# A recommendation tower on one core: layer 1's bf16 products grouped, layer 2 with samples on partitions, layer 3 on VectorE, small loads first

## The chip, the core and the metric

The kernel runs on one core of one Trainium2 chip, as one launch. The metric is the device time of that launch in microseconds (us). Of the kernel before, the median of three runs is 263.16 us (262.48 to 264.62).

## What is computed

For 1024 samples, 26 table rows of 32 numbers each are looked up by id; two CIN layers multiply the fields pairwise and mix them by W1 (128 x 26 x 26) and W2 (128 x 128 x 26); the sums over the 32 numbers are z (256 values a sample); z and 16 dense values go through a three-layer MLP. All of it is fp32.

```python
def _cin_layer(x_prev, x0, W, b):
    return jnp.einsum('bik,bjk,hij->bhk', x_prev, x0, W) + b[None, :, None]
x1 = _cin_layer(e, e, W1, b1)               # e: 1024 x 26 x 32, the looked-up rows
x2 = _cin_layer(x1, e, W2, b2)
z = jnp.sum(jnp.concatenate([x1, x2], axis=1), axis=-1)
h = jnp.concatenate([z, dense_ctx], axis=1)
h = jnp.maximum(h @ W_top1 + b_top1, 0.0)   # 272 -> 512
h = jnp.maximum(h @ W_top2 + b_top2, 0.0)   # 512 -> 256
y = h @ W_top3                              # 256 -> 1
```

## The kernel before, in words

The 1024 samples are 8 tiles of 128. The sums over the 32 numbers are rewritten: per sample, moments (products of field pairs against fields) are formed on TensorE, and z is a matmul of the moments by weights that are worked out once at the start from W1 and W2. Each engine's program is written out by hand, in order; engines wait for one another by semaphores, and TensorE's results go through a ring of four PSUM banks (`ring`), filled in a fixed numbering (`half_fill`, `layer1_fill`; the `F_...` constants at the start) and drained by ScalarE in that order. `ring_bank(n)` makes TensorE wait until the fill four places earlier is drained.

The start: SyncE issues the loads in order (L304 to L321). TensorE keeps warm on the identity (L630), moves the ids of six tables onto rows (L640, L649), repeats the dense weight rows over five groups (L656), transposes the dense rows (L662), transposes W2 (L671) and symmetrised W1 (L675 to L677), forms the CIN weights (L682), picks the first rows (L705) and forms the cubic weights (L734 to L746). ScalarE drains each bank (L826) and, with `zero_blocks` (L832), zeroes two block buffers between drains. VectorE prepares dense parts, symmetrises W1 (lines at L372 and L375), builds one-hot matrices (L529), splits tables (L511) and folds weights, and then makes tile 0's products.

A tile k, from 1 on, on TensorE: `moments(k, 0)` (L720, six ring banks), `layer1(k-1)` (four banks: two bf16 matmuls of dense values L768, two fp32 matmuls of z, L771 and L773), `moments(k, 1)`, `layer2(k-1)` (L783), `pick_rows(k+1)` (L705: six tables of at most 1250 rows are looked up by one-hot matmuls; the first five go into the bank `hot_p`, the sixth into a free part of `h2_bank`), `sums(k)` (L754 to L758, z into `z_bank`), `layer3(k-1)` (L792). ScalarE: `diagonals_au` and `diagonals_t` (L861, L868, block diagonals that the moments need), z's copies (L894, L895), y's copy (L914), the drains of moments (L878 to L888) and of layer 1 with bias and ReLU (L901), and layer 2's with bias and ReLU (L907). VectorE, `make_tile(k)`: transposes of the gathered rows (L543), products of the first half (L552, L575, L375), `add_parts` (L536: the three bf16 parts of the picked rows are added up), transposes and products of the last ten fields, the second half, and `one_hot(k+1)`. GpSimd issues 20 gathers a tile (L364) into one of two buffers. A name as `emb_t<-rows_e` in a row is the tile written and the tile read. A matmul of fp32 values shows as two rows in the trace.

The lines that set the end of a tile on TensorE are these.

```python
for k in range(1, TILES):
    moments(k, 0)
    layer1(k - 1)
    moments(k, 1)
    layer2(k - 1)
    if k + 1 < TILES:
        pick_rows(k + 1)
    sums(k)
    layer3(k - 1)
layer1(TILES - 1)
layer2(TILES - 1)
layer3(TILES - 1)
```

Of the kernel before, what the change touches and what calls it, by code (L numbers as in the profile page):

```python
# [7 lines left out]
BF16 = mybir.dt.bfloat16  # L8
# [5 lines left out]
def build_tower(nc, dense, ids, tables, w_top1, b_top1, w_top2, b_top2, w_top3, w1, b1, w2, b2, out, gram_rows):  # L14
# [5 lines left out]
    P = 128  # L20
# [72 lines left out]
    with ExitStack() as ctx:  # L93
# [43 lines left out]
        wt3 = sb("wt3", [P, C2])  # L137
# [3 lines left out]
        acts = sb("acts", [P, C1 + C2, P])  # L141
        h1_sb, h2_sb = acts[:, 0:C1, :], acts[:, C1:C1 + C2, :]
        cross = acts[:].rearrange("p c b -> p (c b)")[:, 0:GT * N_AU]
        assert GT * N_AU <= (C1 + C2) * P
# [15 lines left out]
        y_sb = sb("y_sb", [1, 2, P])  # L160
# [3 lines left out]
        bias2 = sb("bias2", [P, C2])  # L164
# [8 lines left out]
        def picked_at(x):  # L173

            if x < NX - 1:
                return hot_p[:, x * PARTS * K:(x + 1) * PARTS * K]
            return h2_bank[:, (C2 + 1) * P:(C2 + 1) * P + PARTS * K]

# [6 lines left out]
        HIGH = 1  # L185

# [14 lines left out]


# [7 lines left out]
        y_out = [sem(f"y_out{slot}") for slot in range(2)]  # L210
# [8 lines left out]
        dense_parts, w_ready, w_left = sem("dense_parts"), sem("w_ready"), sem("w_left")  # L219

        w_repeated = sem("w_repeated")
        ring_full, z_full, h2_full, y_full = sem("ring_full"), sem("z_full"), sem("h2_full"), sem("y_full")
# [4 lines left out]
        z_ready, h2_ready, y_ready = sem("z_ready"), sem("h2_ready"), sem("y_ready")  # L227
# [12 lines left out]
        F_CIN_A, F_CIN_U, F_CW = F_CIN + GA // 2, F_CIN + GA, F_CIN + len(CIN)  # L240
        F_M0 = F_CW + -(-NV // 4)
        HALF = 6
        F_T1 = F_M0 + 2 * HALF
        PER_TILE = 2 * HALF + C1
# [5 lines left out]
        def layer1_fill(k):  # L250
            return F_T1 + k * PER_TILE + (HALF if k < TILES - 1 else 0)
# [21 lines left out]
        WARM_UP = (8, 2, 2, 10)  # L273
# [29 lines left out]
        def _(sp):  # L303
            sp.dma_start(ids_all[:], ids.rearrange("(t p) f -> p t f", p=P)).then_inc(ids_in, 16)  # L304
            sp.dma_start(w1_raw, w1.rearrange("h i j -> h (i j)")).then_inc(w1_in, 16)
# [3 lines left out]
            sp.dma_start(w_dense, w_top1[2 * P:2 * P + DC, :]).then_inc(w_dense_in, 16)  # L309
# [8 lines left out]
            with nc.allow_non_contiguous_dma(reason="small vectors onto the partitions"):  # L318
                sp.dma_start(wt3[:], w_top3.rearrange("(c p) a -> p (c a)", p=P)).then_inc(mlp_in, 16)
                sp.dma_start(bias1[:], b_top1.rearrange("(c p) -> p c", p=P)).then_inc(mlp_in, 16)  # L320
                sp.dma_start(bias2[:], b_top2.rearrange("(c p) -> p c", p=P)).then_inc(mlp_in, 16)  # L321
            rows = gram_rows.rearrange("i l b -> (i l) b")
            singles = rows[0:GT * T0, :].rearrange("(t s) b -> s t b", s=T0)
            def store(k):
                sp.wait_ge(y_ready, k + 1)
                sp.dma_start(out[batch(k), :].rearrange("b a -> a b"), y_sb[:, k % 2, :]).then_inc(y_out[k % 2], 16)

            sp.wait_ge(ids_out, 16)
            for k in range(TILES):
# [12 lines left out]
                if k:  # L342
                    store(k - 1)
            store(TILES - 1)
            for slot in range(2):
                sp.wait_ge(y_out[slot], TILES // 2 * 16)
# [23 lines left out]
        def _(dve):  # L370
# [6 lines left out]
            def dense_rows_parts():  # L377
# [3 lines left out]
                at = T0 * RW + R1  # L381
                dve.wait_ge(dense_in, 16)
                nc.vector.memset(view(cin, at + 9 * DC, [RW, TILES], [1, DC]), 0.0).then_inc(dense_parts, 1)
                nc.vector.tensor_tensor(left[0], words, upper_half(words, (1, TILES * DC)),
                                        ALU.subtract).then_inc(dense_parts, 1)
                copy(view(cin, at, [RW, TILES], [3 * DC, 3], [1, DC]),
# [4 lines left out]
                copy(view(cin, at + DC, [RW, TILES], [3 * DC, 3], [1, DC]),  # L391
                     upper_half(left[0], (DC, TILES), (0, 3), (1, DC)), dense_parts)
                dve.wait_ge(dense_parts, 4)
                copy(view(cin, at + 2 * DC, [RW, TILES], [3 * DC, 3], [1, DC]),
# [32 lines left out]
            dve.wait_ge(b_in, 32)  # L427
            for groups, n, f0, at in ((2, GA, 0, R_AA), (1, GT, T0, R_TT)):
# [8 lines left out]
            copy(view(w1_sym, R_ONE, [1, 1]), bias_in[:, 0:1], w1_ready)  # L437
# [3 lines left out]
                view(w1_raw, GA * NF, [1, GA], [NF, GA]), w1_ready)  # L441
# [178 lines left out]
            for k in range(1, TILES):  # L620
                make_tile(k)
                if k + 1 < TILES:
                    one_hot(k + 1)
# [361 lines left out]
```

## Time and profile before

| | |
|---|---|
| median of three runs | 263.16 us |
| profiled execution | 264.25 us, of which the span that the profile shows is 262.4 |
| TensorE, matmul | 255.4 us busy, 97% |
| VectorE | 201.6 us, 77% |
| ScalarE | 175.6 us, 67% |
| GpSimd | 159.3 us, 61% (160 gathers) |

Busy time is a mean over stages. Matmuls are pipelined and their ends are modelled, so the rows of TensorE overlap by some tenths of a us in the timeline; the chain of work that ended last lays them end to end. PE is TensorE, DVE VectorE, ACT ScalarE, POOL GpSimd, SPq the queue of SyncE.

### The profile page before, as it was taken

The page shows a single profiled execution, that of the slowest core. Times are in us where ns is not written, and L with a number is a line of the kernel's source. Part 1 is how long each engine was busy: PE and PEld are TensorE (multiplying, and loading weights), DVE is VectorE, ACT ScalarE, POOL GpSimd, SP SyncE. Part 2 cuts the span into 40 slices and gives each one's busy share as a digit, 9 for nine tenths or more (in the row PEclk, how much of TensorE's full clock was granted, in tenths as well). Part 3 has the DMA queues.
Part 4 walks back from the last instruction along what each step waited for, and adds up shares of the span by engine and source line. Part 5 has one row for each costly group of instructions (what it writes and reads, how often), then busy time and mean ns, then how long its engine had stood idle before and what let it go on. Part 6 is the DMA issues. An engine that isn't in the chain of part 4 may idle for free.

```text
span 262.4 us, 6389 instructions
## 1 busy us (share of the span) xinstructions
PE 255.4 (97%) x2622; PEld 248.0 (95%) x2622; DVE 201.6 (77%) x406; ACT 175.6 (67%) x403; POOL 159.3 (61%) x168
## 2 busy tenths in 40 slices
PE   7798999999999999999999999999999999999996
PEld 7488999999999999999999999999999999999995
DVE  6588799998999999949993999399939993950000
ACT  4387527989676866776677667766777677766513
POOL 4778887777777777777777777777777710000000
PEclk9679999999999999999999999999999999999999
DMA  7660000002600240014002500240024001000000
GB/s 229 184 164 16 8 13 15 17 11 48 149 13 15 50 63 13 15 38 77 15 13 38 74 16 16 38 73 13 16 41 73 15 5 23 4 3 0 16 12 0
DMA packets 18171, 10.77 MB, mean 41 GB/s; under 512 B 6678, under 2 KB 17616, under 8 KB 18016
## 3 DMA queue, kind: packets, MB, share of 16 engines
q1 hardware_dynamic: 11984, 7.69, 11.0%
q0 software_dynamic: 5120, 2.63, 8.3%
q8 instruction: 20, 0.33, 0.5%
q10 hardware_dynamic: 1040, 0.07, 0.3%
q14 instruction: 7, 0.06, 0.1%
HBM read 9.69 MB, written 0.68 MB: 40 GB/s over the span
## 4 chain that ended last, share of the span: by engine, by line
PE 89%; ACT 6%; DMA 3%; SPq 1%; issue 1%
PE ring L720 35%; PE z_bank L754 21%; PE h_bank L783 6%; PE hot_p L705 5%; PE ring L682 3%; PE ring L771 3%; DMA acts<-in_W_top_dram 3%; PE ring L773 3%; ACT block_e L861 2%; PE h_bank L792 2%; PE ring L746 2%; PE ring L768 1%; PE ring L662 1%; PE h_bank L705 1%; ACT early L826 1%; PE ring L734 1%
## 5 line engine op out<-in xcount | busy, mean ns | idle before, releaser
L364 POOL DMA_INDIRECT rows_e<-in_tbl_dram,ids_all x160 | 158.5, 991 | 50.9 <-issue 48.1
L720 PEld LDWEIGHTS ring<-block_e,pairs 128*80 128x80 f32 (+1 forms) x1024 | 95.8, 172 | 1.7 <-issue 1.3
L720 PE MATMUL ring<-block_e,pairs 128*80 128x44 f32 (+1 forms) x1024 | 96.8, 260 | 0.2 <-ACT early L878 0.2
L552 DVE TENSOR_TENSOR pairs<-emb_p,emb_t 128x512 f32<-128x512 f32 (+1 forms) x48 | 63.1, 1343 | 0.3
L754 PE MATMUL z_bank<-early,cubic_w 128*128 128x128 f32 x496 | 57.1, 276 | 0.0
L754 PEld LDWEIGHTS z_bank<-early,cubic_w 128*128 128x128 f32 x496 | 56.0, 192 | 0.0
L878 ACT ACTIVATE early<-ring 128x432 f32<-128x432 f32 x64 | 33.7, 530 | 16.3 <-PE ring L720 15.3
L861 ACT ACTIVATE block_e<-emb_t 32x256 f32<-32x256 f32 x64 | 41.9, 654 | 1.4
L529 DVE TENSOR_SCALAR cin<-cin,row_f 125x768 bf16<-125x768 f32 (+1 forms) x60 | 32.1, 618 | 0.2
L884 ACT ACTIVATE early<-ring 64x160 f32<-64x160 f32 x64 | 19.0, 296 | 17.9 <-PE ring L720 17.5
L552 DVE TENSOR_TENSOR pairs<-hot_p,emb_t 128x800 f32<-128x800 f32 (+1 forms) x32 | 28.0, 920 | 0.3
L536 DVE TENSOR_REDUCE rows_e<-hot_p 128x64 f32<-128x192 f32 (+1 forms) x16 | 5.8, 403 | 19.9 <-PE h_bank L705 19.9
L868 ACT ACTIVATE block_e<-emb_t 32x160 f32<-32x160 f32 x32 | 15.4, 481 | 1.5 <-DVE emb_t L543 0.8
L783 PE MATMUL h_bank<-acts,wt 128*128 128x128 f32 x128 | 16.2, 280 | 0.0
L543 DVE STREAM_TRANSPOSE emb_t<-rows_e 128x256 f32<-128x256 f32 (+3 forms) x48 | 15.4, 345 | 1.0
L894 ACT ACTIVATE z_sb<-z_bank,bias_z 128x128 f32<-128x128 f32 x8 | 2.9, 367 | 18.4 <-PE z_bank L758 18.4
L783 PEld LDWEIGHTS h_bank<-acts,wt 128*128 128x128 f32 x128 | 15.0, 192 | 0.0
L771 PE MATMUL ring<-z_sb,wt 128*128 128x128 f32 x64 | 14.0, 301 | 0.0
L888 ACT ACTIVATE early<-ring 16x320 f32<-16x320 f32 x32 | 13.7, 428 | 0.4
L705 PE MATMUL hot_p<-parts,cin 125*128 125x96 bf16 x280 | 13.3, 204 | 0.0
L705 PEld LDWEIGHTS hot_p<-parts,cin 125*128 125x128 bf16 x280 | 12.9, 97 | 0.1
L901 ACT ACTIVATE acts<-ring,bias 128x128 f32<-128x128 f32 x32 | 10.6, 366 | 3.1 <-PE ring L773 2.9
(110 smaller groups left out, 283.0 us busy)
## 6 DMA issues: line engine op xcount, KB each, us to landing
rows_e<-in_tbl_dram,ids_all POOLq DMA_INDIRECT x160, 2.3
cin<-gram_rows SPq DMA_DIRECT2D x6, 375.0 KB
cubic_w<-in_L_rec_W_dram SPq DMA_DIRECT2D x1, 1664.0 KB, 7.4
wt<-in_W_top_dram SPq DMA_DIRECT2D x2, 512.0 KB, 3.8
parts<-in_tbl_dram SPq DMA_DIRECT2D x6, 125.0 KB
gram_rows<-early SPq DMA_DIRECT2D x8, 80.0 KB
gram<-gram_rows SPq DMA_DIRECT2D x8, 56.0 KB
early<-in_L_rec_W_dram SPq DMA_DIRECT2D x1, 338.0 KB, 3.6
```

Of the source, the lines that this page charges most:

```text
L364: nc.gpsimd.indirect_dma_start(out=rows_e[:, k % 2, f * K:(f + 1) * K], out_offset=None, in_=tables[f], in_offset=bass.IndirectOffsetOnAxi ...
L529: nc.vector.tensor_scalar(dst[:, at:at + n * P], src[:, (j * NX + x) * P:(j * NX + x + n) * P], row_f[:, c:c + 1], None, ALU.is_equal).the ...
L543: nc.vector.transpose(dst, rows_e[:, k % 2, f * K:(f + n) * K]).then_inc(emb_ready, 1)
L552: nc.vector.tensor_tensor(dst, in0, in1, ALU.mult).then_inc(pairs_ready, 1)
L705: mm = nc.tensor.matmul(picked_at(x), hot[:, at:at + P], view(upper, chunk_at(x, c) * K * 2 + BIG, [N_CHUNKS * K * 2, PARTS], [2, K]), sta ...
L720: mm = nc.tensor.matmul(bank[0:rows, to:to + Q * cols], pairs[:, u, b, r0:r0 + rows], view(block_flat[u], b * Q * QS + f0, [QS, Q], [1, co ...
L754: mm = nc.tensor.matmul(z2_bank[:, 0:P], cubic_w[:, c, :], rhs, start=(c == 0), stop=(c == NV - 1))
L771: nc.tensor.matmul(bank[:, 0:P], wt1[:, 1, cols], z_sb[:, 1, :], start=False, stop=False)
L783: mm = nc.tensor.matmul(h2_bank[:, m * P:(m + 1) * P], wt2[:, c, m * P:(m + 1) * P], h1_sb[:, c, :], start=(c == 0), stop=(c == C1 - 1))
L861: nc.scalar.activation(view(block_flat[k % 2 * 2 + h][lanes], q * QS + 1, [Q * QS, UB], [GA, 2], [1, GA]), view(emb[lanes], h * UB, [1, UB ...
L878: nc.scalar.activation(view(m1, at, to, [P, L1], blocks), view(bank[:], 0, [L1, Q], [1, L1], [Q * L1, nb]), ACT.Copy).then_inc(drained, 1)
L884: nc.scalar.activation(view(m2[odd * N_AU:(odd + 1) * N_AU], at, to, [P, NC2], blocks), view(bank[low], odd, [L2, Q], [2, NC2], [Q * L2, n ...
```

## The change

What it does, part by part. **Loads:** the dense weight rows are loaded second instead of sixth; W_top3 and b_top2 are now broadcast to all partitions. **Start:** the dense rows' parts are kept as bf16 and are transposed by bf16 matmuls against the identity's upper halves; the block buffer 3 is zeroed by ScalarE behind the CIN drains instead of ahead of W2's; the wait for the CIN biases stands behind the symmetrising; the warm-ups are 4 and 12 instead of 2 and 10 matmuls long. **Picked rows:** the sixth table's rows go into a ring bank (`pick_fill`) and are copied by ScalarE into `last_picks` in SBUF, and `hot_full` is given after the fifth. **Layer 1:** the bf16 products of three banks stand ahead of all fp32 ones. **Layer 2:** the ReLU'd layer-1 tile is the stationary side and the weights move, so samples lie on partitions. **Layer 3:** VectorE adds the bias in PSUM, and one operation takes the ReLU, multiplies by w and sums into a column of `y_sb`; at the end one transpose, one copy and one store take all y out, instead of a store for each tile.

```diff
-        WARM_UP = (8, 2, 2, 10)
+        WARM_UP = (8, 4, 2, 12)
...
             sp.dma_start(ids_all[:], ids.rearrange("(t p) f -> p t f", p=P)).then_inc(ids_in, 16)
+            sp.dma_start(w_dense, w_top1[2 * P:2 * P + DC, :]).then_inc(w_dense_in, 16)
             sp.dma_start(w1_raw, w1.rearrange("h i j -> h (i j)")).then_inc(w1_in, 16)
...
-            sp.dma_start(w_dense, w_top1[2 * P:2 * P + DC, :]).then_inc(w_dense_in, 16)
...
             dve.wait_ge(w1_in, 16)
-            dve.wait_ge(b_in, 32)
...
+            dve.wait_ge(b_in, 32)
+            copy(view(w1_sym, R_ONE, [1, 1]), bias_in[:, 0:1], w1_ready)
...
+                    if x == NX - 1:
+                        dve.wait_ge(drained, pick_fill(k) + 1)
+                        src = last_picks
...
+            def output(k):
+
+                h2 = h2_bank[:, 0:N2]
+                dve.wait_ge(h2_full, k + 1)
...
+                nc.vector.tensor_tensor(h2, h2, bias2[:], ALU.add).then_inc(h2_biased, 1)
+                dve.wait_ge(h2_biased, k + 1)
+                nc.vector.scalar_tensor_tensor(h2, h2, 0.0, wt3[:], ALU.max, ALU.mult,
+                                               accum_out=y_sb[:, k:k + 1]).then_inc(y_ready, 1)
...
                 products_au(k, 0)
+                if k >= 2:
+                    output(k - 2)
                 add_parts(k)
...
-                    mm = nc.tensor.transpose(bank[0:DR, i * P:(i + 1) * P],
-                                             view(cin, (T0 + k) * RW + R1 + c * DR, [1, DR]), ident[:])
+                    mm = nc.tensor.matmul(bank[0:DR, i * P:(i + 1) * P],
+                                          view(cin_halves, ((T0 + k) * RW + R1) * 2 + c * DR, [1, DR]),
+                                          upper_half(ident[:], (1, P)), start=True, stop=True)
...
+                    dst = ring_bank(pick_fill(k))[:, 0:PARTS * K] if x == NX - 1 else \
+                        hot_p[:, x * PARTS * K:(x + 1) * PARTS * K]
...
+                for m in range(C1 - 1):
+                    dense_products(m)
                 for m in range(C1):
+                    if m == C1 - 1:
+                        dense_products(m)
                     bank = ring_bank(layer1_fill(k) + m)
                     cols = slice(m * P, (m + 1) * P)
-                    for g in range(2):
-                        nc.tensor.matmul(bank[:, 0:P], dense_w[:, g, cols], dense_t[:, g, batch(k)],
-                                         start=(g == 0), stop=False)
                     pe.wait_ge(z_ready, k * 2 + 1)
...
+                if k:
+                    pe.wait_ge(y_ready, k)
+                for c in range(C1):
+                    pe.wait_ge(drained, layer1_fill(k) + c + 1)
+                    mm = nc.tensor.matmul(h2_bank[:, 0:N2], h1_sb[:, c, :], wt2[:, c, :],
+                                          start=(c == 0), stop=(c == C1 - 1))
                 mm.then_inc(h2_full, 1)
...
-                layer3(k - 1)
             layer1(TILES - 1)
             layer2(TILES - 1)
-            layer3(TILES - 1)
+            pe.wait_ge(y_ready, TILES)
+            nc.tensor.transpose(z_bank[0:TILES, 0:P], y_sb[:], ident[:]).then_inc(y_full, 1)
...
-            zero_blocks(3)
             for n in range(F_W2T, F_GW):
...
                 drain(F_CIN + n, view(cin, f0 * RW + R1, [RW, fields], [1, cols]), P, fields * cols)
+            zero_blocks(3)
...
+            def last_pick(k):
+                drain(pick_fill(k), last_picks, P, PARTS * K)
...
                 sums(k - 1)
-                if k >= 2:
-                    layer3(k - 2)
                 moments(k, 0)
                 layer1(k - 1)
                 moments(k, 1)
-                layer2(k - 1)
+                if k + 1 < TILES:
+                    last_pick(k + 1)
```

TensorE between two tiles, from the last z sum of a tile, before (`hot_p`, `ring`, `z_bank` and `h_bank` are PSUM banks; lines are those of the kernel that the rows belong to):

```order
L758 MATMUL z_bank<-gram,gram_w 128x128
L792 MATMUL h_bank<-acts,wt 1x128 x2
L720 MATMUL ring<-block_e,pairs 128x108 x8
L720 MATMUL ring<-block_e,pairs 80x44 x8
L720 MATMUL ring<-block_e,pairs 128x108 x8
L720 MATMUL ring<-block_e,pairs 80x44 x8
L768 MATMUL ring<-dense_t,dense_w 128x128 x2
L771 MATMUL ring<-z_sb,wt 128x128
L773 MATMUL ring<-z_sb,wt 128x128
L768 MATMUL ring<-dense_t,dense_w 128x128 x2
```

The same place in the changed kernel:

```order
L777 MATMUL z_bank<-gram,gram_w 128x128
L739 MATMUL ring<-block_e,pairs 128x108 x8
L739 MATMUL ring<-block_e,pairs 80x44 x8
L739 MATMUL ring<-block_e,pairs 128x108 x8
L739 MATMUL ring<-block_e,pairs 80x44 x8
L786 MATMUL ring<-dense_t,dense_w 128x128 x6
L798 MATMUL ring<-z_sb,wt 128x128
L800 MATMUL ring<-z_sb,wt 128x128
L798 MATMUL ring<-z_sb,wt 128x128
```

The layer-3 products are gone, the moments follow the z sums directly, and six bf16 products stand together.

ScalarE at the start, from the copy of the repeated dense weights to the drains of W2 (`early`) and of the CIN weights (`cin`), before:

```order
L842 ACTIVATE wt<-h_bank 80x512
L826 ACTIVATE dense_t<-ring 80x512 x4
L832 ACTIVATE block_e<-ident 128x1792
L826 ACTIVATE early<-ring 128x512 x6
L826 ACTIVATE early<-ring 128x256
```

And in the changed kernel, up to the first drain of the cubic weights:

```order
L861 ACTIVATE wt<-h_bank 80x512
L845 ACTIVATE dense_t<-ring 80x512 x4
L845 ACTIVATE early<-ring 128x512 x6
L845 ACTIVATE early<-ring 128x256
L869 ACTIVATE gram_w<-ring 128x128
L870 ACTIVATE gram_w<-ring 112x256
L845 ACTIVATE cin<-ring 128x2x224 x8
L845 ACTIVATE cin<-ring 128x3x160 x3
L845 ACTIVATE cin<-ring 128x160
L851 ACTIVATE block_e<-ident 128x1792
L845 ACTIVATE acts<-ring 128x96
```

The zeroing (128x1792) has moved behind the last CIN drain, and behind it stands the copy of the last picked rows (128x96).

VectorE in tile 2 of the changed kernel, from the last product of the first half to the transposes of the last fields:

```order
L375 COPY pairs<-emb_p 128x16x16
L553 TENSOR_TENSOR h_bank<-h_bank,bias 128x256
L555 SCALAR_TENSOR_TENSOR h_bank,y_sb<-h_bank,wt 128x256
L541 TENSOR_REDUCE rows_e<-hot_p 128x64
L541 TENSOR_REDUCE rows_e<-hot_p 128x3x32
L541 TENSOR_REDUCE rows_e<-acts 128x32
L559 STREAM_TRANSPOSE emb_t<-rows_e 128x320
```

The two operations of L553 and L555 are new there, and the third reduction reads SBUF (`acts`) instead of `h_bank`.

## Rows read from the trace of the kernel before

**Rows 1.** Chain that ended last, middle: start us, us, engine tile line, instructions.
```profile
71.53 5.84 PE ring L720 x64
...
123.89 0.53 PE h_bank L792 x4
124.42 6.03 PE ring L720 x64
130.45 0.11 PE ring L768 x2
130.56 0.28 PE ring L771 x2
130.84 0.22 PE ring L773 x2
...
138.74 1.86 PE h_bank L783 x16
...
142.77 6.99 PE z_bank L754 x62
```

**Rows 2.** The same chain, the start.
```profile
3.27 7.25 DMA acts<-in_W_top_dram
...
10.56 1.99 PE h_bank L656 x2
...
16.13 0.59 ACT dense_t L826
16.72 1.59 ACT block_e L832
18.31 3.18 ACT early L826 x7
...
21.53 9.04 PE ring L682 x52
```

**Rows 3.** Stretches: us, five engines' busy time, then granted clock, DMA share, GB/s.
```profile
9.00:10.00 1.00, 0.00 (x0) 0.00 (x0) 0.00 (x0) 0.55 (x1) 0.73 (x1) 0.56 0.59 49
...
15.00:16.00 1.00, 1.00 (x7) 0.91 (x6) 1.00 (x2) 0.63 (x2) 0.70 (x2) 0.53 1.08 324
16.00:17.00 1.00, 1.00 (x11) 1.00 (x11) 1.00 (x3) 0.87 (x2) 0.69 (x2) 1.00 0.76 109
```

**Rows 4.** VectorE's timeline, start: start us, us, instruction, count, [idle before it <-releaser].
```profile
10.43 0.17 DVE L375 COPY pairs<-early 128x16 f32<-128x16 f32 x1 [2.65 <-DMA bias_in<-in_L_rec_b_dram]
...
42.76 1.78 DVE L552 TENSOR_TENSOR pairs<-hot_p,emb_t 128x800 f32<-128x800 f32 x2
```

**Rows 5.** TensorE's timeline: the first moments.
```profile
47.16 4.00 PE L720 MATMUL ring<-block_e,pairs 128*128 128x108 f32 x40
```

**Rows 6.** ScalarE's timeline, the same tile as in the chain.
```profile
141.15 5.38 ACT L861 ACTIVATE block_e<-emb_t 32x256 f32<-32x256 f32 x8
...
150.46 0.37 ACT L894 ACTIVATE z_sb<-z_bank,bias_z 128x128 f32<-128x128 f32 x1 [1.92 <-PE z_bank L758]
```

**Rows 7.** GpSimd's timeline, two gathers, and the line's times from issue to landing.
```profile
29.47 3.11 POOL L364 DMA_INDIRECT rows_e<-in_tbl_dram,ids_all  x1 [0.30 <-issue]
...
79.06 0.94 POOL L364 DMA_INDIRECT rows_e<-in_tbl_dram,ids_all  x1 [0.31 <-issue]
...
DMA to landing us min/median/max: 2.2/2.3/4.5
```

**Rows 8.** VectorE's timeline in tile 4.
```profile
132.69 0.75 DVE L543 STREAM_TRANSPOSE emb_t<-rows_e 128x256 f32<-128x256 f32 x2
...
142.80 0.72 DVE L536 TENSOR_REDUCE rows_e<-hot_p 128x64 f32<-128x192 f32 x2 [3.95 <-PE h_bank L705]
...
146.59 1.99 DVE L552 TENSOR_TENSOR pairs<-emb_p,emb_t 128x512 f32<-128x512 f32 x2
```

**Rows 9.** ScalarE's timeline, the end.
```profile
259.31 0.62 ACT L907 ACTIVATE acts<-h_bank,bias 128x128 f32<-128x128 f32 x2 [1.47 <-PE h_bank L783]
...
260.62 0.27 ACT L914 ACTIVATE y_sb<-h_bank 1x128 f32<-1x128 f32 x1 [0.69 <-PE h_bank L792]
```

More of the change, by code:

```diff
@@ L209, in build_tower @@
         gram_out, gram_in = sem("gram_out"), sem("gram_in")
-        y_out = [sem(f"y_out{slot}") for slot in range(2)]
+        y_out = sem("y_out")
         ident0, ident_ready, row_ready = sem("ident0"), sem("ident_ready"), sem("row_ready")
@@ L250, in layer1_fill, with pick_fill @@
         def layer1_fill(k):
-            return F_T1 + k * PER_TILE + (HALF if k < TILES - 1 else 0)
+            return F_T1 + k * PER_TILE + (HALF if k < TILES - 1 else -1)
+        def pick_fill(k):
+            return F_PICK if k == 0 else F_T1 + (k - 1) * PER_TILE - 1
         def half_end(k, h):
@@ L341, in _ @@
                     spread_ids(sp, k + 2, ids_rest[:, k * NX * P:(k + 1) * NX * P])
[L342 to L346, printed above, removed]
+            sp.wait_ge(y_copied, 1)
+            sp.dma_start(out.rearrange("(t b) a -> t (b a)", b=P), y_rows).then_inc(y_out, 16)
+            sp.wait_ge(y_out, 16)
         @block.gpsimd
@@ L488, in fold_weights @@
                 fold(*FOLD_UU_A)
-                dve.wait_ge(drained, F_CW)
+                dve.wait_ge(drained, F_PICK)
                 fold(*FOLD_TT)
@@ L623, in _ @@
                     one_hot(k + 1)
+            output(TILES - 2)
+            output(TILES - 1)
         @block.tensor
@@ L763, in layer1, with dense_products @@
                     pe.wait_ge(w_parts, 2)
+                def dense_products(m):
+                    bank = ring_bank(layer1_fill(k) + m)
+                    for g in range(2):
+                        nc.tensor.matmul(bank[:, 0:P], dense_w[:, g, m * P:(m + 1) * P], dense_t[:, g, batch(k)],
+                                         start=(g == 0), stop=False)
+                for m in range(C1 - 1):
+                    dense_products(m)
                 for m in range(C1):
+                    if m == C1 - 1:
+                        dense_products(m)
                     bank = ring_bank(layer1_fill(k) + m)
                     cols = slice(m * P, (m + 1) * P)
-                    for g in range(2):
-                        nc.tensor.matmul(bank[:, 0:P], dense_w[:, g, cols], dense_t[:, g, batch(k)],
-                                         start=(g == 0), stop=False)
                     pe.wait_ge(z_ready, k * 2 + 1)
```

99 lines of the change are left out of this document (37 added, 62 removed).

## The prediction

> **What bounds the kernel now.** I read the chain that ended last first, since it says which engine a saved microsecond must come from. In the middle of the run it is TensorE alone, matmul after matmul: from the layer-3 products at 123.89 to the next z sums ending at about 150.43 a tile takes 26.5 us with no other engine in it [rows 1]. So there each microsecond taken off TensorE counts in full, until another engine's work is late. Before 21.5 us it is something else [rows 2]: a 32 KB load of the dense weight rows, issued sixth, takes 7.25 us to land; the repeating product L656 and the dense transposes L662 wait for it, and then ScalarE drains, zeroes a block buffer (1.59) and drains seven banks of W2 (3.18) until L682 may start at 21.53. Third, the granted clock: TensorE falls from 2.4 to 1.2 GHz just as it goes idle for that load (mean 0.56 between 9 and 10) and is back by 16 [rows 3]. Last, the timelines of the engines that could become late: VectorE's start [rows 4], TensorE's first moments [rows 5], ScalarE's diagonals [rows 6], GpSimd's gathers [rows 7], VectorE's tile [rows 8].
>
> All sums are against the profiled execution: span 262.4, time 264.25. That is 1.1 above the median of the runs, 263.16, so the answer is carried over to the median at the end.
>
> **Start-up.** The load now stands second. Nothing large is ahead of it there; it should land between the 2.3 that a gather takes and the 7.25 that it takes now [rows 2, 7], and even the later end is before TensorE is free of the id products, at about 9 [rows 3] (9.1 with two more warm-up matmuls). L656 then runs at once. If the clock stays at 2.4 GHz its 1.99 become 0.9 (1024 columns at the 0.87 ns of L682, below), to 10.0. The 16 dense transposes become bf16 matmuls: a bf16 matmul of 128 columns is 0.055 (0.11 for two, the L768 row), so 16 take 0.9, where L662 now fills 12.55 to 16.13 [rows 1, 2], and ScalarE is now the slow one. It drains five banks of 0.59 to about 13.0, no longer zeroes block 3 here, and needs 3.18 for the seven W2 banks [rows 2]: 16.2. L682 starts at 16.2 instead of 21.53: **-5.3**. If the clock falls at 9.1 as before, L656 ends at 11.0, the small products at 12.6, the warm-up at 13.5; the first W2 banks then come at 0.9 each, and the seventh is drained at 18.5: **-3.0**.
>
> What hides the rest: the zeroing (1.59) goes behind the CIN drains, where ScalarE waits for the next TensorE bank; if that cover were gone it would cost 1.6 once. VectorE waits 2.65 for the bias load before it symmetrises W1; now only the copy of the bias waits, 21 small operations stand ahead of it, and about 1.5 remain as gain. Its folds then follow drains that come 5.3 earlier, so I take VectorE to be 4.4 earlier. Tile 0's first half of pairs ends at 44.5 and TensorE's moments begin at 47.16 [rows 4, 5]: 2.6 of slack, of which 0.9 is used. The warm-up ahead of tile 1 has two more fp32 matmuls of 0.22: **+0.45**. The two broadcast loads (256 rows of 1 KB) are issued long before the first use.
>
> **Layer 1, eight times.** A bank is 0.11 bf16, 0.28, 0.22 [rows 1]: the first fp32 matmul behind a bf16 one takes 0.06 more than the second. With three banks' bf16 products ahead this is paid twice a tile instead of four times: 0.12. The three banks are free then, as ScalarE has drained all but the last of the half's six. The seven inner tiles: **-0.9** (the eighth is under the tail).
>
> **Layer 2, eight times.** Eight fp32 matmuls of 128 columns (16 passes) become four of 256 (8 passes). No row shows 256 columns; L682 moves 32 passes of 224 and 20 of 160 in 9.04, 0.87 ns a column, so a pass is 0.22 and eight 1.79 against 1.86 [rows 1, 2]. Bounds 0 and -0.1; I take -0.05: **-0.4**.
>
> **Layer 3, seven times on TensorE.** Removed are 0.53 for the two products and the gap behind them: the moments of a first half take 6.03, where those of tile 1, with no layer 3 ahead of them, take 5.84: 0.19 [rows 1]. But ScalarE now has to drain the last picked field. Its diagonals began at 141.15, behind layer 2's drains; now they stand behind a 128 x 96 drain that waits for the last pick, which ended at 142.77. A 128 x 128 z copy with bias takes 0.37, so 0.27 with its wake-up is my estimate, and the diagonals begin at 143.04, 1.89 later [rows 1, 6]. ScalarE had 1.92 to spare before the z copies. So diagonals and z sums end together, at 150.43, and the moments, which need the diagonals, begin 0.05 late and keep the gap of 0.19. I take -0.48 for the six that stand ahead of moments: **-2.9** (bounds -0.72, no gap, and -0.3).
>
> **VectorE's two operations.** Bias and ReLU-times-w over 128 x 256 in PSUM, each between half of the 1.0 that a product of 128 x 512 takes (two in 1.99) and all of it [rows 8]; I take 0.6. In tiles 2 to 7 they fall into the 3.95 that VectorE waits for the picked rows [rows 8]: nothing, while that wait is over 1.3. Queued behind them are the reductions and transposes that GpSimd and ScalarE wait for.
>
> **Gathers.** GpSimd is not made faster. The 16th gather of tile 2 is issued at 79.06 and lands 2.3 later, 81.4 [rows 7]. From there VectorE needs 6.2 for transposes and products up to its wait (132.69 to 138.85), 1.25 for the new pair, and 3.8 to the first half's pairs (142.80 to 146.59) [rows 8]: 92.7. TensorE would want tile 2's moments at 66.7 + 25.9 = 92.6 (tile 1's begin 4.85 before 71.53 [rows 1], and a tile takes 26.54 - 0.12 - 0.05 - 0.48). So the two meet. Later tiles are safer: a gather takes 0.94 and a pause of 0.30, 20 of them 25.0 a tile. Bounds 0 and +2 (below); I take **+0.3**.
>
> **Tail.** From the last z sums to the end of layer 1 the old path is 0.53 + 4 x 0.61; the new one waits 0.45 for the z copy, beside which the bf16 products run, then 0.06 + 3 x 0.44 + 0.61: -0.55. From layer 2's end to y's copy it was 259.31 to 260.89, 1.58 [rows 9]; now 0.6 + 0.6 + a small transpose (0.3, under layer 3's 0.53) + 0.27 and four hand-overs, 2.0 to 2.1: +0.5. **-0.05**.
>
> Sum: -5.3 + 0.45 - 0.9 - 0.4 - 2.9 + 0.3 - 0.05 = -8.8; 264.25 becomes 255.4, and on the median 263.16 becomes 254.4.
>
> **The rivals.** (a) The clock still falls at 9.1. For it: in [rows 3] it fell behind id products that use 48 partitions, and these stay. Against it: the idle stretch that followed, up to 10.56, is gone. Start-up -3.0 and no gather edge: -6.8, 256.4.
> (b) An edge bites harder: gathers are held up (one took 3.11 instead of 0.94 during VectorE's folds [rows 7], which now run without pauses), or ScalarE's diagonals come 0.5 late in each tile. 2 us later gathers cost 2.0; 0.5 in each of six tiles costs 3.0. Gain 4 to 6: 257 to 259.
> (c) Better than the sum: no gap behind the z sums, no gather edge: -10.5, 252.7.
> (d) No change: gains of the start are taken back by the gathers altogether. Tile 2's sixteen would have to land at 88 or later instead of 81.4; then some 2 to 3 us remain: 261.
> (e) Slower: the clock falls at 9.1 and stays low far into the weights' work, because TensorE's work up to there is small products and transposes with pauses. L682 starts at 18.5, and each 2 us of low clock from there cost 1. By 32 the gain of -6.8 is spent, by 38 it is slower by over 1%; low until 41 gives 263.16 - 6.8 + 11.3 = 267.7. Against it: between 15 and 16, while the dense transposes ran, the clock rose, and it stayed up [rows 3].
> The Trainium skill ("TensorE: Matmul & The Clock Gate", Part 4: PE-mode transpose) says that the full clock does not engage for transposes, which are not counted as busy; by that rule (e), 267.7, would be likelier than (a). The trace disagrees: the clock rose during the 16 dense transposes, to 1.00 from 16 on, and the measurement decides here.
>
> **How the numbers follow.** Forecast 0.42, (a) 0.25, (b) 0.13, (c) 0.10, (d) 0.07, (e) 0.03. The range leaves out most of (c)'s far end, the upper end of (b), (d) and (e): 252.6 to 257.8. A measurement of this kernel tells about 1%, 2.6 us, from no change: faster 0.90 (the forecast, (a), (b), (c)), same 0.07, slower 0.03.
>
> **What would show it.** L682 (now L703) starting at 16 to 16.5, or at 18 to 19 with a clock of 0.5 between 9 and 13; the zeroing behind the CIN drains. A tile of 25.9 in the chain, with no layer-3 row, four 256-column products of about 1.8, and one short ScalarE or pause entry ahead of each first half of moments. VectorE's wait ahead of the reductions shorter, its wait for gathers new in tile 2. A tail of two VectorE operations. I am wrong if L703 starts later than 19, if the tile stays above 26.3, or if VectorE or GpSimd stands in the chain in the middle.

## The result, and the profile after

The changed kernel takes 257.4 us (median of four, 256.81 to 258.64) beside 263.85 for the kernel before on the same chip: a ratio of 0.9753, 95% interval 0.9721 to 0.9784. The forecast was 254.4, its range 252.6 to 257.8, and rival (a) stood at 256.4. Measured again with the last experiments it was 257.28 (six runs), ratio 0.9757 (0.9712 to 0.9802). Executions of the changed kernel differ by up to 3.6 us (255.71 to 259.35 in the six), and their mean clocks run from 0.985 to 1.000; but the clock alone doesn't order the times, since at 1.000 or 0.999 its spans run from 253.9 to 256.1 in all ten. So each trace below is read together with its own clock. Medians take all executions, ratios leave out those more than 1.5% above a kernel's shortest.

The profiled execution took 258.64 us, span 256.8. TensorE is busy for 251.2 us (98%), VectorE 209.9 (82%), ScalarE 170.9 (67%), GpSimd 159.4 (62%). Line numbers are now those of the changed kernel: L669 id products, L676 repeating product, L682 dense matmuls, L650 warm-ups, L692 W2 transposes, L703 CIN weights (the first CIN products of the expectations), L739 moments, L786, L798 and L800 layer 1, L811 layer 2, L722 picked rows, L773 to L777 z sums, L553 and L555 VectorE's two operations, L559 and L568 its transposes and products, L845 ScalarE's drain, L851 its zeroing, L880 and L887 diagonals. Where an experiment adds a line ahead of them, they are one further (L740 for L739).

The start, TensorE's timeline (start us, us, instruction, count, idle before it):

```profile
5.31 1.90 PE L650 MATMUL z_bank<-ident 128*128 128x128 f32 x8
7.14 2.88 PE L669 MATMUL ring<-ids_t,ident 48*125 48x128 f32 x24
9.96 1.50 PE L676 MATMUL h_bank<-acts 16*80 16x512 f32 x2
11.39 1.93 PE L682 MATMUL ring<-ident,cin 128*80 128x128 bf16 x16
13.12 1.16 PE L650 MATMUL z_bank<-ident 128*128 128x128 f32 x4
14.07 4.64 PE L692 MATMUL ring<-ident,cubic_w 128*128 128x128 f32 x26
...
19.51 4.81 PE L703 MATMUL ring<-pairs,early 128*128 128x224 f32 x24 [0.47 <-ACT early L845]
```

and the clock in stretches of the same execution (behind the stretch its length and five engines' busy time, with counts in parentheses, then the granted clock, DMA share and GB/s):

```profile
10.00:11.00 1.00, 1.00 (x3) 0.17 (x2) 0.00 (x0) 0.60 (x1) 0.69 (x2) 0.74 0.42 105
11.00:12.00 1.00, 1.00 (x7) 0.61 (x7) 0.99 (x6) 0.50 (x1) 0.90 (x1) 0.50 0.41 131
...
17.00:18.00 1.00, 1.00 (x10) 1.00 (x9) 0.45 (x5) 0.86 (x2) 0.81 (x1) 0.84 0.73 195
18.00:19.00 1.00, 1.00 (x10) 0.79 (x8) 0.75 (x4) 1.00 (x3) 0.69 (x2) 1.00 0.78 198
```

The load no longer holds anything up: L676 follows the id products without a wait. But the clock fell to 1.2 GHz at about 10.5 and came back at about 17.3, though TensorE was busy throughout, unlike in [rows 3], where it was idle as it fell. At the low clock L682 takes 1.93 and the W2 transposes 4.64. The CIN weights begin at 19.51 instead of 21.53 [rows 2]: 2.0 earlier, where the forecast said 5.3.

A tile, in the chain that ended last (start us, us, engine tile line, count):

```profile
139.38 0.45 PE ring L722 x10
139.83 0.02 issue
139.86 0.25 ACT acts L845
140.11 0.53 ACT block_e L880
...
147.01 0.49 ACT block_e L887
147.50 0.04 issue
147.54 6.10 PE ring L739 x64
153.65 0.34 PE ring L786 x6
153.98 0.28 PE ring L798 x2
154.26 0.22 PE ring L800 x2
```

This answers [rows 1]. Layer 3 is gone; six bf16 matmuls stand in one piece; and the chain leaves TensorE between the last picked field and the moments: ScalarE's drain (0.25) and its twelve diagonals end at 147.50, and the moments wait for them. In [rows 6] the diagonals were done 1.92 ahead. TensorE's waits ahead of the first-half moments, before and after (us in total, times, longest), say the same: before, the weight load waited behind layer 3 for nothing that the profile shows, now it waits for ScalarE.

```profile
PEld ring L720 <- issue: 1.3, 6, 0.2
...
PEld ring L739 <- ACT block_e L887: 1.4, 6, 0.3
```

First-half moments begin at 95.63, 121.56, 147.54, 173.53, 199.49 and 225.45, a tile of 25.96 instead of 26.54.

The end, same view, answering [rows 9]:

```profile
251.87 1.74 PE h_bank L811 x8
253.61 0.02 issue
253.63 0.44 DVE h_bank L553
254.08 0.02 issue
254.10 0.43 DVE h_bank L555
```

VectorE's waits of the whole execution have a new entry (us in total, times, longest): its transposes wait for gathers in five tiles, but the pairs are in time each time and TensorE never waits for them.

```profile
DVE emb_t L559 <- DMA rows_e<-in_tbl_dram,ids_all: 5.9, 5, 1.4
```

### The profile page after: what moved, and what is told of

Same layout as the page of the kernel before. It is cut to its first block, busy times and chain, and to the rows that moved or that the text cites. A ratio compares the mean times of both kernels' runs of the same rounds, so it can differ in the third digit from the quotient of the medians.

```text
span 256.8 us, 6236 instructions
## 1 busy us (share of the span) xinstructions
PE 251.2 (98%) x2535; PEld 244.4 (95%) x2535; DVE 209.9 (82%) x430; ACT 170.9 (67%) x388; POOL 159.4 (62%) x168
## 4 chain that ended last, share of the span: by engine, by line
PE 81%; ACT 16%; issue 1%; DVE 0%; POOL 0%; POOLq 0%; DVEq 0%
PE ring L739 36%; PE z_bank L773 11%; ACT block_e L880 10%; PE h_bank L811 6%; PE hot_p L722 5%; ACT block_e L887 4%; PE ring L703 4%; PE ring L798 3%; PE ring L800 3%; PE z_bank L650 3%; PE ring L765 2%; PE ring L722 1%; PE ring L692 1%; PE ring L786 1%; PE ring L669 1%
## 5 line engine op out<-in xcount | busy, mean ns | idle before, releaser
L739 PEld LDWEIGHTS ring<-block_e,pairs 128*80 128x80 f32 (+1 forms) x1024 | 95.8, 172 | 1.8 <-ACT block_e L887 1.4
L739 PE MATMUL ring<-block_e,pairs 128*80 128x44 f32 (+1 forms) x1024 | 96.8, 260 | 0.4 <-ACT early L897 0.2
L568 DVE TENSOR_TENSOR pairs<-emb_p,emb_t 128x512 f32<-128x512 f32 (+1 forms) x48 | 63.5, 1355 | 0.3
L773 PE MATMUL z_bank<-early,cubic_w 128*128 128x128 f32 x496 | 57.1, 276 | 0.0
L773 PEld LDWEIGHTS z_bank<-early,cubic_w 128*128 128x128 f32 x496 | 56.1, 192 | 0.1
L897 ACT ACTIVATE early<-ring 128x432 f32<-128x432 f32 x64 | 33.7, 530 | 15.4 <-PE ring L739 14.4
L880 ACT ACTIVATE block_e<-emb_t 32x256 f32<-32x256 f32 x64 | 42.1, 659 | 1.4
L568 DVE TENSOR_TENSOR pairs<-hot_p,emb_t 128x800 f32<-128x800 f32 (+1 forms) x32 | 28.2, 932 | 0.3
L553 DVE TENSOR_TENSOR h_bank<-h_bank,bias 128x256 f32<-128x256 f32 x8 | 3.4, 425 | 26.1 <-PE h_bank L811 26.1
L559 DVE STREAM_TRANSPOSE emb_t<-rows_e 128x256 f32<-128x256 f32 (+3 forms) x48 | 15.5, 348 | 6.8 <-DMA rows_e<-in_tbl_dram,ids_all 5.9
L887 ACT ACTIVATE block_e<-emb_t 32x160 f32<-32x160 f32 x32 | 15.4, 482 | 0.8
L811 PE MATMUL h_bank<-wt,acts 128*128 128x256 f32 x64 | 15.7, 388 | 0.0
L722 PEld LDWEIGHTS hot_p<-parts,cin 125*128 125x128 bf16 x280 | 12.9, 96 | 0.9
L845 ACT ACTIVATE acts<-ring 128x96 f32<-128x96 f32 x8 | 2.0, 250 | 17.4 <-PE ring L722 17.3
L798 PE MATMUL ring<-z_sb,wt 128*128 128x128 f32 x64 | 13.2, 288 | 0.2 <-ACT z_sb L913 0.2
L722 PE MATMUL hot_p<-parts,cin 125*128 125x96 bf16 x280 | 13.3, 204 | 0.0
L811 PEld LDWEIGHTS h_bank<-wt,acts 128*128 128x128 f32 x64 | 11.6, 191 | 1.2
L800 PE MATMUL ring<-z_sb,wt 128*128 128x128 f32 x64 | 12.4, 275 | 0.0
```

The costliest lines, as they stand in the source:

```text
L568: nc.vector.tensor_tensor(dst, in0, in1, ALU.mult).then_inc(pairs_ready, 1)
L722: mm = nc.tensor.matmul(dst, hot[:, at:at + P], view(upper, chunk_at(x, c) * K * 2 + BIG, [N_CHUNKS * K * 2, PARTS], [2, K]), start=(c == ...
L739: mm = nc.tensor.matmul(bank[0:rows, to:to + Q * cols], pairs[:, u, b, r0:r0 + rows], view(block_flat[u], b * Q * QS + f0, [QS, Q], [1, co ...
L773: mm = nc.tensor.matmul(z2_bank[:, 0:P], cubic_w[:, c, :], rhs, start=(c == 0), stop=(c == NV - 1))
L798: nc.tensor.matmul(bank[:, 0:P], wt1[:, 1, cols], z_sb[:, 1, :], start=False, stop=False)
L800: nc.tensor.matmul(bank[:, 0:P], wt1[:, 0, cols], z_sb[:, 0, :], start=False, stop=True).then_inc(ring_full, 1)
```

## The experiments

The first question was the start: was it TensorE at 1.2 GHz, or ScalarE's drains, and do the start and the rest add up?

**start_only.** The kernel before with the start's edits alone: the load second, bf16 dense matmuls, the zeroing behind the CIN drains, the later wait for the bias, and `WARM_UP = (8, 4, 2, 10)`.

> The kernel before with the start's edits alone (load second, bf16 dense transposes, zeroing behind the CIN drains, later bias wait, two more warm-up matmuls). Theory: the start is worth what TensorE's clock leaves of it. Where the clock falls to 1.2 GHz near 10 us the first CIN products begin near 19.5 instead of 21.5 and the span is 2 us shorter; where it stays up, ScalarE's drains set them to about 17.6 and the span is 4 us shorter. Rival: what the start gives is taken back later by gathers or by VectorE: the first CIN products come earlier, but moments(0, 0) begin at 47.2 as before, and the time is that of before within 1 us.

Measured 262.08 us, before 264.08, ratio 0.9928 (0.9892 to 0.9965). In its trace the clock was low only from 11.0 to about 14.4, and the CIN weights began at 18.19, between the two expected cases. Of these 3.3 us, 2.7 are left in the span (259.7 beside 262.4), and the median is 2.0 lower: most of the gain reaches the end, and the rival falls.

**start_undone.** The changed kernel with all of these edits taken back.

> The changed kernel with the start of before. Theory: the parts add, and the rest of the change is worth what the forecast's terms say: -0.9 (layer 1) -0.4 (layer 2) -2.9 (layer 3) +0.45 (warm-up ahead of tile 1) -0.05 (tail), together 3.8 us below before, or 4.2 with the tail of -0.45 that the trace shows; first CIN products at 21.5, tile 25.95. Rival: half of the tile's gain needs the earlier start (gathers or VectorE would be the bound otherwise): a tile of 26.2 and 2 us below before.

Measured 260.52, before 264.08, ratio 0.9871 (0.9832 to 0.9909): 3.6 below, against 3.8 forecast for these parts. Its tile is 25.97 (96.31 to 122.28 in the chain). So the tile's gain doesn't need the earlier start; most of the forecast's error lies in the start. The two experiments together give 5.6 us, the changed kernel 6.4; their ratios multiply to 0.980 beside 0.9753, which the intervals don't tell apart, so the parts add as far as these runs show. In the trace the CIN weights begin at 20.20, not at the 21.53 of before: TensorE sat idle 1.85 ahead of L676, much as in [rows 3], but the clock stayed at 1.00 and fell only at 12.3, with TensorE busy.

**zero_back.**

```diff
+            zero_blocks(3)
             for n in range(F_W2T, F_GW):
                 ...
             for n, (f0, fields, cols) in enumerate(CIN):
                 drain(F_CIN + n, ...)
-            zero_blocks(3)
```

> The changed kernel with the zeroing of block 3 (1.70 us of ScalarE) back ahead of the W2 drains. Theory: TensorE's W2 transposes at 1.2 GHz set the end of this stretch, and ScalarE waits 1.05 and 0.26 for them; the zeroing fills those waits, and the first CIN products come 0 to 0.4 later where the clock is low, 1.6 later where it is not. Rival: ScalarE sets it at either clock: 1.6 later in any case.

Measured 258.57 us, before 264.08, ratio 0.9793 (0.9753 to 0.9834). The clock was low from 10.3 to 17.1, as in the changed kernel's trace. ScalarE's timeline:

```profile
14.00 1.71 ACT L851 ACTIVATE block_e<-ident 128x1792 f32<-128x1792 f32 x1
15.59 1.08 ACT L845 ACTIVATE early<-ring 128x512 f32<-128x512 f32 x2
16.88 2.47 ACT L845 ACTIVATE early<-ring 128x512 f32<-128x512 f32 x5 [0.20 <-PE ring L692]
```

The zeroing fills the wait, two banks are drained at once, and ScalarE waits for TensorE again. The CIN weights begin at 19.40, span 256.7: nothing lost in this trace. At the low clock TensorE's W2 transposes set the start, not ScalarE's drains. The other case, 1.6 later where the clock stays up, was not traced; the median is 1.2 above the changed kernel's 257.4, and the intervals overlap.

**load_back.** The load of the dense weight rows in sixth place again, nothing else.

> The changed kernel with the load of the dense weight rows back in sixth place. Theory: the load's place is most of the start's gain. The repeating product waits for it until 10.5, so the first CIN products begin near 17.5 with the clock up and near 20.5 with it low, 1 us later than in the changed kernel in either case, and the time is 0 to 1 us above it. Rival: the idle stretch ahead of the load lets the clock fall each time, and the time is 2 us above the changed kernel.

Measured 257.88 (257.4 to 259.61), before 263.98, ratio 0.9775 (0.974 to 0.9811). L676 waits 1.55 for the load and begins at 10.61, the CIN weights at 18.66, with the clock low for a part of the stretch. The median is 0.6 above the changed kernel's 257.28 on the same chip, and the intervals overlap. The theory that the load's place is most of the start's gain is not borne out: its gain is at most small, and these runs don't tell it from none.

**no_third_warm_up.** `WARM_UP = (8, 4, 0, 12)`.

> The changed kernel without the two warm-up matmuls between the dense products and the W2 transposes. Theory (TensorE at 1.2 GHz is the bound there): they take 0.95 at the low clock, so the first CIN products come 0.9 earlier where the clock is low (18.6), and about the same where it is up. Rival (ScalarE's drains set it): no difference. Second rival: the two matmuls bring the clock back sooner, and without them it stays low longer: no gain, or up to 1 us later.

Measured 258.67 (257.97 to 261.43), before 264.08, ratio 0.9779 (0.9739 to 0.9818). The profiled execution answered another question: its clock stayed up, and the CIN weights began at 15.94, as forecast; yet its span is 259.6, 2.8 longer than that of the trace above, and it is the longest of the five (the others took 257.97 to 258.8). The case with the clock low was not traced. TensorE's timeline, and the clock further on:

```profile
15.94 8.36 PE L703 MATMUL ring<-pairs,early 128*128 128x224 f32 x47 [0.63 <-ACT early L845]
...
63.59 2.84 PE L650 MATMUL ring<-ident 128*128 128x128 f32 x24
69.22 9.30 PE L739 MATMUL ring<-block_e,pairs 128*128 128x108 f32 x64 [2.79 <-DVE pairs L568]
```

```profile
68.00:70.00 2.00, 0.78 (x7) 0.81 (x8) 2.00 (x4) 1.16 (x4) 1.39 (x3) 1.00 0.12 14
70.00:72.00 2.00, 2.00 (x12) 2.00 (x12) 2.00 (x3) 0.53 (x1) 1.48 (x2) 0.52 0.15 23
```

TensorE is ready for tile 1 at 66.4 and waits 2.79 for VectorE's pairs; behind the pause the clock is at 1.2 GHz, and the moments take 9.30 instead of 6. VectorE had waited 1.93 for tile 1's last gather. That gather was issued at 59.61 and took 6.49 to land, beside the 512 KB load and the third spread of the ids, which SyncE issues when tile 0's moments are drained. An earlier start brings these loads forward, onto the gathers, which it can't bring forward. This made a new theory: the start is bounded by tile 1's gathers.

**loads_after_gathers.** As the kernel just shown, and SyncE waits for tile 1's gathers before these loads.

```diff
                     sp.wait_ge(w_parts, 2)
+                    sp.wait_ge(gathered[1][1], 16 * len(GATHERED_T))
                     sp.dma_start(wt2[:], ...).then_inc(wt2_in, 16)
```

> The kernel without the third warm-up, and the W2 layer load and the third spread of the ids wait until tile 1's gathers have landed. New theory: an early start is spent on tile 1's gathers, the last of which took 6.5 us to land beside the 512 KB load and the spread instead of 2.4. Where the clock stays up in the start (first CIN products at 16), the last gather lands within 3 us, VectorE doesn't wait 1.93 ahead of its second transposes, moments(1, 0) begin at 67 to 67.5 instead of 69.2, the clock doesn't fall near 70, and the time is 2 to 4 us below the kernel without this wait. Where the clock is low in the start, nothing changes (moments(1, 0) at 69 to 70). Rival: the gathers themselves, issued 1.25 apart and held up by VectorE's folds, are too late: VectorE still waits over 1.5 there.

Measured 256.3 (255.8 to 259.14), before 264.27, ratio 0.9738 (0.9678 to 0.9798). The profiled execution kept its clock (CIN weights at 16.52): the wait for the gathers is gone, and

```profile
67.08 6.08 PE L740 MATMUL ring<-block_e,pairs 128*128 128x108 f32 x64
```

span 254.0. The interval is too wide to tell the time from the changed kernel's or from that of no_third_warm_up; the trace is what shows the mechanism.

**after_again.** The changed kernel itself, beside three others.

> The changed kernel itself, beside the three others. Theory (two bounds in the start): where its clock falls near 10.5, the first CIN products begin near 19.5 and moments(1, 0) at 70; where the clock stays up, they begin near 16.5, but moments(1, 0) only at 68 to 69, since the last gather of tile 1 lands late beside the 512 KB load; so the two differ by 1 to 2 us in the end and not by 3. Rival: where the clock stays up, the 3 us of the earlier first CIN products arrive at moments(1, 0) in full, at 67.

Measured 257.28 (255.71 to 259.35). The profiled execution (256.67 us, span 254.9) had the clock up throughout, so the changed kernel shows both cases:

```profile
5.31 1.40 PE L650 MATMUL z_bank<-ident 128*128 128x128 f32 x8
...
16.32 7.95 PE L703 MATMUL ring<-pairs,early 128*128 128x224 f32 x44 [0.62 <-ACT early L845]
...
67.93 6.07 PE L739 MATMUL ring<-block_e,pairs 128*128 128x108 f32 x64 [1.14 <-DVE pairs L568]
```

and in its chain, the gather and VectorE behind it:

```profile
59.10 5.71 DMA rows_e<-in_tbl_dram,ids_all
64.80 0.02 issue
64.83 0.51 DVE emb_t L559
```

The traffic of 60 to 62 us, here and in loads_after_gathers (last number, GB/s):

```profile
60.00:62.00 2.00, 2.00 (x20) 2.00 (x20) 2.00 (x3) 1.93 (x4) 1.39 (x3) 1.00 0.75 251
```

```profile
60.00:62.00 2.00, 2.00 (x20) 2.00 (x20) 2.00 (x3) 1.93 (x4) 1.39 (x3) 1.00 0.05 8
```

The CIN weights begin 3.2 earlier than in the first trace, tile 1's moments 2.05 earlier, and the span is 1.9 shorter: 1.14 of the 3.2 went to the wait behind the gather. Profiled executions side by side, in us:

| kernel | CIN weights begin | TensorE waits ahead of tile 1 | tile 1's moments begin |
|---|---|---|---|
| before | 21.53 | - | 71.53 |
| changed, clock low 10.5 to 17.3 | 19.51 | - | 69.98 |
| changed, clock up (after_again) | 16.32 | 1.14 | 67.93 |
| no_third_warm_up | 15.94 | 2.79 | 69.22 |
| group_undone (below) | 15.58 | 3.72 | 69.83 |
| loads_after_gathers | 16.52 | - | 67.08 |
| combined (below) | 16.05 | 0.53 | 67.09 |

In the rows without the held-back loads, a start earlier than 16.3 goes with a later tile 1; in the two with them it doesn't.

**short_warm_up.** `WARM_UP = (8, 4, 2, 6)`.

> The changed kernel with six warm-up matmuls ahead of tile 1 instead of twelve. Theory: TensorE is not waiting for anything there, pairs and diagonals are ready at 68.6 and the warm-up ends at 69.98, so tile 1 begins 1.3 earlier, and the time is 1.3 below the changed kernel. Rival: the pause of up to 1 us or the gathers' edge lets the clock fall or delays tile 1: no gain, or up to 2 us slower.

Median 259.59 (255.87 to 263.55), before 264.27, ratio 0.9725 (0.9696 to 0.9753). In the profiled execution (263.17 us) the second part of the rival came true, as in no_third_warm_up: CIN weights at 15.56, TensorE waits 2.47 for the pairs, tile 1's moments begin at 69.56 and take 10.79. So in that execution the six matmuls that I took for waste would have filled a pause. It isn't all that made it long: TensorE had already waited 1.32 for VectorE's pairs ahead of tile 0's moments. The times fall into two groups, 255.87 to 257.33 and 261.84 to 263.55, three each. The first three are no slower than the changed kernel (ratio 0.9725 beside 0.9757), the gain of 1.3 can't be told from their spread, and none of them was traced.

Two experiments are on the tile.

**group_undone.** Layer 1's bf16 products in front of each bank's fp32 ones, as before.

```diff
-                for m in range(C1 - 1):
-                    dense_products(m)
                 for m in range(C1):
-                    if m == C1 - 1:
-                        dense_products(m)
+                    dense_products(m)
```

> The changed kernel with layer 1's bf16 products in front of each bank's fp32 ones, as before. Theory: a switch from bf16 to fp32 costs 0.06, four of them instead of two a tile: layer 1 takes 2.45 instead of 2.34 and a tile 26.06 instead of 25.95; with the bf16 products of the last layer 1 no longer hidden behind the z copy, 1.0 to 1.2 us above the changed kernel. Rival: the order is worth nothing, as the bf16 products cost 0.11 a bank wherever they stand: same time.

Measured 259.89, before 264.27, ratio 0.984 (0.9818 to 0.9862). In the chain the first-half moments begin 26.06 to 26.08 apart, as expected (25.96 in the changed kernel):

```profile
126.56 6.10 PE ring L739 x64
...
152.64 6.10 PE ring L739 x64
```

From the last z sums to the end it is 8.02 instead of 7.65. Together that is 1.0, but the median is 2.6 above the changed kernel's 257.28. The profiled execution can't explain the other 1.6: it is the longest of the five (264.42; the others took 259.69 to 260.44), and lost 3.72 to the gathers and then its clock for a time. Where the 1.6 lies in the others stays open.

**pick_first.** The sixth picked field's products first, so that ScalarE can drain them early.

```diff
-                for x in range(NX):
+                for x in (NX - 1, *range(NX - 1)):
...
-                    if x == NX - 2:
-                        mm.then_inc(hot_full, 1)
-                mm.then_inc(ring_full, 1)
+                    if x == NX - 1:
+                        mm.then_inc(ring_full, 1)
+                mm.then_inc(hot_full, 1)
```

> The changed kernel with the sixth picked field's products first instead of last. Theory (ScalarE's edge): its drain and the twelve diagonals behind it start 1.8 earlier, end before the z sums, and moments(k, 0) of tiles 2 to 7 follow the z sums without the break: 0.23 for each of six tiles, tile 25.7 instead of 25.95, 1.4 us below the changed kernel. Rival: the break belongs to the semaphore wait or to the z copies, not to the late diagonals: a tile of 25.95 and no difference. VectorE's reductions start 0.45 later in either case, inside its slack.

Median 257.0 (254.71 to 259.42), before 264.27: too wide for a verdict on the time. The trace settles the mechanism. ScalarE, then the chain:

```profile
135.73 0.25 ACT L845 ACTIVATE acts<-ring 128x96 f32<-128x96 f32 x1 [0.98 <-PE ring L722]
...
145.13 0.37 ACT L913 ACTIVATE z_sb<-z_bank,bias_z 128x128 f32<-128x128 f32 x1 [1.76 <-PE z_bank L777]
```

```profile
119.22 0.22 PE z_bank L777 x2
119.44 5.84 PE ring L739 x64
...
144.87 0.22 PE z_bank L777 x2
145.09 5.84 PE ring L739 x64
```

ScalarE now has 1.76 to spare ahead of the z copies, the moments follow the z sums directly, and take 5.84, not 6.10. A tile is 25.65, 0.32 less; I had expected 0.23, the break alone, and the late start of up to 0.07 goes too. The start is that of after_again to 0.02 (CIN weights 16.32, moments 67.91), and the span 253.2 instead of 254.9.

**combined.** pick_first, loads_after_gathers, and no third warm-up. **combined_warm** keeps the third warm-up.

> The changed kernel with three edits: sixth picked field first, the 512 KB load and the third spread behind tile 1's gathers, no third warm-up. The edits act in different places, so they should add: tile 25.65 (0.33 less, six times: 2.0) and moments(1, 0) at 67.1 where the clock stays up, a span near 252.0 and a time near 253.8; where the clock is low in the start, moments(1, 0) near 69.5 and 255.5 to 257. Rival: with the tile shorter, VectorE or GpSimd becomes the bound and the tile stays above 25.8.

> As the combined kernel, but with the third warm-up (two matmuls) kept. Theory: with the clock low the two matmuls cost 0.95 there, with the clock up they cost nothing, as ScalarE's drains set the first CIN products; so the same best time as the combined kernel, and 0 to 1 us more in the median. Rival: they keep the clock from falling, and the median is lower than without.

combined 255.01 (254.03 to 256.07), ratio to before 0.9666 (0.963 to 0.9702); combined_warm 255.17 (253.69 to 256.83), 0.9677 (0.9634 to 0.972). The changed kernel, on the same chip: 0.9757 (0.9712 to 0.9802). So combined is 2.3 us below the changed kernel, and the third warm-up makes no difference that these runs tell. Its chain:

```profile
118.62 5.84 PE ring L740 x64
...
144.27 5.84 PE ring L740 x64
```

a tile of 25.65, and tile 1's moments at 67.09 behind a wait of 0.53, now for VectorE's own work. In the trace the edits add: span 252.3, where 252.0 was expected. The median is 1.2 above the 253.8 that was expected with the clock up; the executions differ by 2.

## Why the prediction was right or wrong

The sign and the range held; the predicted time was 3.0 too low. Of these, 0.7 is the kernel before, whose median is 263.85 here beside the 263.16 that the forecast started from; the rest is gain, 6.4 instead of 8.8. That is nearer to rival (a)'s 6.8 than to the forecast, and the range held because it took (a) in. Cut at the moments of tile 1, the two profiled executions say where. Behind the cut the forecast was -3.95 (layer 1, layer 2, layer 3, tail, and +0.3 for gathers), and measured is (256.8 - 69.98) - (262.4 - 71.53) = -4.05, or -3.9 in after_again. That this agrees is in part luck: six tiles gave 0.58 each instead of 0.65, the tail gave 0.4 more, and the +0.3 wasn't there. Ahead of the cut it was -5.3 + 0.45 = -4.85, and measured is -1.55 with the clock low and -3.60 with it up.

- **The start, -5.3: mis-sized.** Its steps came near where the clock stayed up: 16.32 against the forecast 16.2, with ScalarE draining without a pause. With the clock low, it is rival (a), and worse than its -3.0: -2.0. One step was put at 0.1 and cost 1.1: the two more warm-up matmuls. All four take 1.90, 0.24 a row, where the warm-up ahead of tile 1 takes 0.11 a row (the clock column reads 1.00 from 5 to 7 all the same), and the id products begin at 7.14, where they began at 6.04 before; in after_again it is 6.64. And from the first W2 transpose to the last drain it is 5.4 instead of 5.0, with 4.64 for the 26 transposes. The argument against (a), that the idle stretch is gone, did not hold: the clock fell with TensorE busy. Which case an execution falls into, the kernel doesn't set: the same code shows both. One thing goes with it in the traces: where these eight warm-up rows took 1.79 to 1.91 (the first trace, zero_back, start_only), the clock fell between 10.2 and 11.0; where they took 1.05 to 1.60 and nothing waited for the load (after_again and seven others), it stayed up. Why stays open.
- **Gathers, +0.3: the wrong tile.** I looked at tile 2's 16th gather, which is in time. The step that failed is that a gather lands 2.3 after its issue [rows 7]: tile 1's last one took 5.7, since loads that the earlier start brings forward run beside it. The forecast had tile 1's moments at 66.7; TensorE was ready at 66.8, and waited until 67.93. The row itself gave 4.5 as the longest landing, and I took the middle.
- **Warm-up, +0.45: right** (2.68 instead of 2.23), but it isn't lost: it covers part of the wait for tile 1 (in short_warm_up's trace that wait is 2.47).
- **Layer 1, 0.12 a tile: right**, 2.34 in the chain instead of 2.45, and group_undone gives 0.10. **Layer 2, 0.05: right**, 1.80 instead of 1.86.
- **Layer 3, 0.48 a tile: near in size, wrong about the gap.** 0.53 + 6.03 became 6.10 and a start up to 0.07 late: about 0.4. ScalarE's drain took 0.25 (estimate 0.27), and diagonals and z sums end together, as worked out. What the forecast took for a fixed gap, 0.19, was not kept. Before, it stood behind layer 3's products, with the diagonals 1.92 early; it went with them, and a wait of 0.26 for the late diagonals came in its place. With the diagonals early again (pick_first) the moments take 5.84, with no gap.
- **VectorE's pair: smaller** than 0.6 each: 0.44 and 0.43, and 0.14 for the accumulated sum. The **tail** is -0.45, not -0.05: layer 1 gives 0.36 instead of 0.55, layer 2's last turn 0.11, which the forecast has in its own term, and from there to the last copy it is 0.02 longer, not 0.5.
- **The rivals.** (a) is what the first trace shows. (b) holds where the clock stays up: 1.14 by the gathers, more in the experiments. (c) and (d) did not come. (e) neither: the clock came back at 17.3, during the W2 transposes, with nothing else on TensorE since about 14.3. The transposes are again no bar to the full clock, as the forecast read from [rows 3] against the Trainium skill ("TensorE: Matmul & The Clock Gate", Part 4: PE-mode transpose), which says that it doesn't engage for them; the measurement decides.

## What to carry to other kernels

A stretch made shorter ends at the next thing that it doesn't move: list every producer of the next stage with its own pace (here 40 gathers, issued 1.25 apart) and check the last of them, with its landing time under the traffic that the shortcut itself brings forward. A drain that another engine's long list stands behind belongs ahead of the other products of its group, even where its own time is a quarter of a microsecond. And before warm-up work is taken out, look at what the stage behind it waits for: where that comes late anyway, the work only hid the wait.

## What the runs showed of the hardware

The granted clock fell with TensorE busy: in the first trace from 1.00 to 0.50 at 10.5, behind id products of 48 rows and a repeating product of 16 rows, and in after_again it did not, with the same work. In start_undone it stayed at 1.00 through an idle stretch of 1.85 and fell at 12.3. A pause of 1.14 us ahead of tile 1 left it up in after_again and pick_first; pauses of 2.47, 2.79 and 3.72 were followed by 0.50 for 7 to 10 us.

GpSimd's gathers take 0.94 to issue, but more while VectorE works on two operands from SBUF. In after_again:

```profile
25.72 2.38 POOL L364 DMA_INDIRECT rows_e<-in_tbl_dram,ids_all  x1 [0.30 <-issue]
28.40 2.58 POOL L364 DMA_INDIRECT rows_e<-in_tbl_dram,ids_all  x1 [0.30 <-issue]
31.28 0.94 POOL L364 DMA_INDIRECT rows_e<-in_tbl_dram,ids_all  x1 [0.30 <-issue]
```

During the folds and the splitting of the tables (L372, L511, between 19.4 and 30.1) five gathers took 10.1 instead of 4.7; during products with one operand in PSUM (from 31.8) they took 0.94. The Trainium skill ("SBUF — State Buffer", SBUF: two separate sides) says that VectorE and GpSimd share one pair of SBUF ports, held for a whole instruction, and names VectorE's operations with two SBUF inputs among those that hold it, against a GpSimd operation that reads SBUF. A gather reads its ids there (`ids_all`), and this trace agrees. These 5.4 us stand in the pace that tile 1's gathers are late by; no run here moved the folds to see what it would give.
